# The mixer's turns and exponents on 32 rows of the array, sines ahead of exponents, first head's products in two parts of tokens

## The diff under test

Turns and exponents use 32 rows of the array for a product, and a batch alternates between two groups of rows, one for each of its two PSUM banks; high and low parts of the arguments are now separate products (14 for a batch of turns, 4 for one of exponents). The steps table has half the entries, and the constants' rows are set on chip. The sines come ahead of all exponents; ScalarE copies all eight parts of the states; the last doubling is made in two halves; the placing is divided anew; head 0's and head 1's products are made for each part of tokens, head 0's first part between the two means.

```diff
-    GROWN = (6, 4)
+    GROWN = (6, 2)
     PAIR = 2
-    FIRST_DECAYS = 2
-    ACT_TURNS, DVE_TURNS = (0, 1, 2, 3, 6, 7), (4, 5)
     QUAD = 4
-    HALVES = CHGRP // 2
-    BATCHES = NCH // HALVES
+    PLACES = [divmod(n, 4) for n in range(16)]
+    ACT_PLACES = (12, 8)
+    HALVES = ROWGRP // 2
+    BATCHES = NCH // ROWGRP
...
-        self.STEPS = sb("m_steps", [P, CHGRP, SPAN], F32R)
+        self.STEPS = sb("m_steps", [P, ROWGRP, SPAN], F32R)
         self.ROWS = sb("m_step_rows", [P, STEP_ROWS * P + 1], F32R)
...
     def of_batch(self, t, m):
 
-        return t[:, m * self.HALVES:(m + 1) * self.HALVES].rearrange("p h b -> p (h b)")
-
-    def place_of_turns(self, m):
-
-        return self.FIRST_DECAYS + m
-
-    def place_of_exponents(self, m):
-
-        return m if m < self.FIRST_DECAYS else self.BATCHES + m
+        g, x = m // 2, m % 2
+        return t[:, g * CHGRP:(g + 1) * CHGRP].rearrange("p (y x h) b -> p y x (h b)", y=2, x=2)[:, :, x]
 
...
-    def gpsimd(self, pool):
+        return self.core.PS[:, b:b + 2]
+
+    def gpsimd(self, pool, stream):
         core = self.core
-        pool.dma_start(self.STEPS[:, :, :], self.steps).then_inc(self.steps_in, 16)
-        pool.dma_start(self.ROWS[:, :], self.step_rows).then_inc(self.rows_in, 16)
+        rows = self.ROWS[:, :].bitcast(F32)
+        pool.memset(rows[:, 0:P:2], 0.25 / ROWGRP).then_inc(self.rows_set, 1)
+        pool.memset(rows[:, 1:P:2], 0.0).then_inc(self.rows_set, 1)
+        pool.memset(rows[:, P:2 * P], ROUND / ROWGRP).then_inc(self.rows_set, 1)
+        pool.memset(rows[:, 2 * P:3 * P], -ROUND / ROWGRP).then_inc(self.rows_set, 1)
+        pool.memset(rows[:, 3 * P:], 1.0).then_inc(self.rows_set, 1)
         pool.memset(core.EPS[:, :], EPS).then_inc(core.mean_set, 1)
         pool.memset(core.MEAN_W[:, :], 1.0 / D).then_inc(core.mean_set, 1)
-
-    def both(self, t, rows):
-
-        return wide(t[rows].rearrange("p (g n) -> p g n", g=2)[:, :, :, None], [P // 2, 2, NST, 2])
-
-    def part(self, t, rows, j):
-
-        return t[rows, :, j].rearrange("p g (n r) -> p g n r", r=2)
-
-    def highs(self, act, t, source, done):
-        for j in range(2):
-            own = slice(j * CHGRP, (j + 1) * CHGRP)
-            last = act.copy(self.part(t, own, j), self.both(source, own))
-        last.then_inc(done, 1)
-
-    def lows(self, dve, t, source, highs, done):
+        pool.wait_ge(self.loaded, 16)
+        stream.bring_early_high(pool, stream.WHOLE)
+        pool.dma_start(self.STEPS[:, :, :], self.steps).then_inc(self.steps_in, 16)
+        for u in range(stream.WHOLE + 1, stream.READY):
+            stream.bring_early_high(pool, u)
+        stream.bring_early_lows(pool)
+
+    def both(self, t):
+
+        return wide(t.rearrange("p (g n) -> p g n", g=2)[:, :, :, None], [P, 2, NST, 2])
+
+    def part(self, t, n):
+
+        return t[:, n].rearrange("p g (n r) -> p g n r", r=2)
+
+    def high(self, act, t, source, done):
+        act.copy(self.part(t, 0), self.both(source)).then_inc(done, 1)
+
+    def low(self, dve, t, source, highs, done):
         dve.wait_ge(highs, 1)
-        for j in range(2):
-            own, other = slice(j * CHGRP, (j + 1) * CHGRP), slice((1 - j) * CHGRP, (2 - j) * CHGRP)
-            last = dve.tensor_tensor(self.part(t, other, j), self.both(source, own), self.part(t, own, j).bitcast(F32), ALU.subtract)
-        last.then_inc(done, 1)
+        dve.tensor_tensor(self.part(t, 1), self.both(source), self.part(t, 0).bitcast(F32), ALU.subtract).then_inc(done, 1)
 
...
-        self.lows(dve, self.DECAY, self.DR, self.decay_highs, self.decay_lows)
-        self.lows(dve, self.TURN[:, 0], ANG[:, self.ONE], self.turn_highs, self.turn_lows)
+        self.low(dve, self.TURN[:, 0], ANG[:, self.ONE], self.turn_highs, self.turn_lows)
...
+        self.low(dve, self.DECAY, DR, self.decay_highs, self.decay_lows)
...
             if k == self.LAST:
-                dve.tensor_tensor(self.X[:, 0, :, :, :, 0], wr, pr, ALU.mult)
-                dve.tensor_tensor(self.X[:, 1, :, :, :, 0], wi, pi, ALU.mult)
-                dve.tensor_tensor(self.X[:, 0, :, :, :, 1], wi, pr, ALU.mult)
-                dve.tensor_tensor(self.X[:, 1, :, :, :, 1], wr, wide(as_g(Q1)[:, :, None, :], s), ALU.mult).then_inc(self.levels, 1)
+                s[2] = n // 2
+                for a in (slice(0, n // 2), slice(n // 2, n)):
+                    dve.tensor_tensor(self.X[:, 0, :, a, :, 0], wr[:, :, a], wide(as_g(self.PR[:, k])[:, :, None, :], s), ALU.mult)
+                    dve.tensor_tensor(self.X[:, 1, :, a, :, 0], wi[:, :, a], wide(as_g(self.PI[:, k])[:, :, None, :], s), ALU.mult)
+                    dve.tensor_tensor(self.X[:, 0, :, a, :, 1], wi[:, :, a], wide(as_g(self.PR[:, k])[:, :, None, :], s), ALU.mult)
+                    dve.tensor_tensor(self.X[:, 1, :, a, :, 1], wr[:, :, a], wide(as_g(Q1)[:, :, None, :], s), ALU.mult).then_inc(self.levels, 1)
...
-        self.turn_in(dve, dve.tensor_copy, self.DVE_TURNS, self.u_dve)
         for g in range(NGRP):
             self.multiply(dve, g)
-        self.place(dve, dve.tensor_copy, 0, range(self.QUAD // 2, self.QUAD), self.mixed_dve)
-
-    def turn_in(self, eng, copy, ns, done):
+        self.place(dve, dve.tensor_copy, 0, self.PLACES[self.ACT_PLACES[0]:], self.mixed_dve)
+
+    def turn_in(self, act, ns):
 
         for n in ns:
             g, a0 = n % 2, 4 * (n // 2)
-            eng.wait_ge(self.u_turned, n + 1)
-            copy(self.U[:, g * P:(g + 1) * P, a0:a0 + 4],
-                 self.core.PS[:, self.TURN_BANKS[n % 2]].rearrange("p (a h) -> p h a", a=4)).then_inc(done, 1)
-
-    def place(self, eng, copy, half, channels, done):
+            act.wait_ge(self.u_turned, n + 1)
+            act.copy(self.U[:, g * P:(g + 1) * P, a0:a0 + 4],
+                     self.core.PS[:, self.TURN_BANKS[n % 2]].rearrange("p (a h) -> p h a", a=4)).then_inc(self.u_in, 1)
+
+    def place(self, eng, copy, half, places, done):
 
         eng.wait_ge(self.grown, half + 1)
         b = self.GROWN[half]
         rows = self.core.PS[:, b:b + 2].rearrange("p b n -> p (b n)").rearrange("p (s e q j) -> p j e q s", e=self.PAIR, q=DC, j=4)
-        for i in channels:
+        for i, j in places:
             c = slice(half * NCH // 2 + i, (half + 1) * NCH // 2, self.QUAD)
-            for j in range(4):
-                last = copy(self.core.HT[32 * j:32 * j + 32, :, c], rows[32 * i:32 * i + 32, j, i % self.PAIR])
-        last.then_inc(done, 1)
+            last = copy(self.core.HT[32 * j:32 * j + 32, :, c], rows[32 * i:32 * i + 32, j, i % self.PAIR])
+            if (i, j) == places[-1] and done is not None:
+                last.then_inc(done, 1)
 
...
+        stream.early_negative(act, stream.WHOLE)
         act.wait_ge(self.args, 2)
-        self.highs(act, self.DECAY, self.DR, self.decay_highs)
+        self.high(act, self.DECAY, self.DR[:, :], self.decay_highs)
         act.wait_ge(self.args, 3)
-        self.highs(act, self.TURN[:, 0], self.ANG[:, self.ONE], self.turn_highs)
+        self.high(act, self.TURN[:, 0], self.ANG[:, self.ONE], self.turn_highs)
...
-        decays((0, 1))
...
-        for u in range(stream.WHOLE, stream.READY):
-            rotations((u - stream.WHOLE,))
+        rotations((0, 1))
+        for u in range(stream.WHOLE + 1, stream.READY):
             stream.early_negative(act, u)
-        rotations((3, 4))
-        turn_in((0, 1))
+            rotations((u - stream.WHOLE + 1,))
+        rotations((4,))
+        self.turn_in(act, (0, 1))
         rotations((5, 6))
-        turn_in((2, 3))
+        self.turn_in(act, (2, 3))
         rotations((7,))
-        decays(range(2, 6))
-        turn_in((6, 7))
-        decays((6, 7))
-        self.place(act, act.copy, 0, range(self.QUAD // 2), self.mixed_act)
+        decays((0, 1))
+        self.turn_in(act, (4, 5))
+        decays((2, 3))
+        self.turn_in(act, (6, 7))
+        decays(range(4, self.BATCHES))
+        self.place(act, act.copy, 0, self.PLACES[:self.ACT_PLACES[0]], self.mixed_act)
...
-        const = lambda n: self.ROWS[:, n * P:(n + 1) * P]
-        ones = wide(self.ROWS[:, STEP_ROWS * P:], [P, BANK])
+        const = lambda n, rows: self.ROWS[rows, n * P:(n + 1) * P]
+        ones = lambda rows: wide(self.ROWS[rows, STEP_ROWS * P:], [ROWGRP, BANK])
 
         def wait_pair(n):
 
             before = n - self.PAIRS
-            if before >= self.BATCHES + self.FIRST_DECAYS:
+            if before >= self.BATCHES:
                 pe.wait_ge(self.decays, before - self.BATCHES + 1)
-            elif before >= self.FIRST_DECAYS:
-                pe.wait_ge(self.rotations, before - self.FIRST_DECAYS + 1)
             elif before >= 0:
-                pe.wait_ge(self.decays, before + 1)
-
-        def products(n, batch, weights):
-
-            bank, c = 2 * (n % self.PAIRS), self.HALVES * (batch % 2)
-            for x in range(2):
```

(177 more changed lines are left out.)

2 lines of the change are left out of this document (removed).

## The program it belongs to

```
H, N, L = 256, 64, 512                       # tokens of an image, states, features
w = -exp(log_w_real) + 1j * w_imag; dtA = w * exp(log_dt)
h = 2 * Re( sum_n C * (exp(dtA) - 1) / w * exp(dtA * arange(L)) )     # the mixer: [256, 512]
h = concat([cls_tok, h])                     # 257 tokens
h = h + attention(layernorm(h))              # 16 heads of 128
h = h + experts(layernorm(h))                # product keys, 4096 experts of rank one
```

## The kernel as it stood

| what | value |
|---|---|
| time, 3 runs | 322.18 us (322.09 to 322.79) |
| the profiled execution | 322.66 us |
| its span, slowest core | 320.6 us (320.8 for the core whose rows are shown below) |
| span over the cores, granted TensorE clock | 319.7 to 320.8 us, 0.977 to 0.989 |
| busy over the span | TensorE 93%, VectorE 74%, ScalarE 67%, GpSimd 18% |
| DMA | 47.44 MB, mean 148 GB/s |

### One profiled run, no edit

How to read it: one execution, slowest core, us unless ns; L and a number is a source line. 1 busy time by engine, 2 the same in 40 slices (tenths; PEclk the granted TensorE clock), 3 DMA queues, 4 the chain that set the end, 5 groups by cost and what they waited for, 6 DMA issues and landing times.

```text
span 320.6 us, 7471 instructions; the slowest of 8 cores (319.7 to 320.8 us)
## 1 busy us (share of the span) xinstructions
PE 299.2 (93%) x2322; PEld 278.5 (87%) x2322; DVE 236.6 (74%) x543; ACT 214.7 (67%) x557; POOL 56.9 (18%) x86
## 2 busy tenths in 40 slices
PE   4699996999999999988999989999999999998993
PEld 4688786989899999888999989999999999986893
DVE  3979798666866666636657577699999989888362
ACT  1597767467688877545765155998999988981200
POOL 4012006200332333101120000203533512000000
PEclk9989999888999999999999999999999999999998
DMA  7949200664799999905798400406799989422301
GB/s 190 312 157 158 41 2 4 134 206 131 207 241 263 237 245 271 272 3 152 177 238 218 140 3 0 131 2 122 148 245 235 207 198 164 114 85 67 131 2 66
DMA packets 18582, 47.44 MB, mean 148 GB/s; under 512 B 2032, under 2 KB 3312, under 8 KB 18416
## 3 DMA queue, kind: packets, MB, share of 16 engines
q0 software_dynamic: 10368, 21.17, 33.5%
q1 hardware_dynamic: 8176, 25.79, 24.7%
HBM read 46.43 MB, written 0.53 MB: 146 GB/s over the span
## 4 chain that ended last, share of the span: by engine, by line
PE 78%; DVE 11%; issue 5%; ACT 3%; DMA 1%; DVEq 0%; ACTq 0%
PE psum L95 46%; PE psum L1292 14%; PE psum L1311 4%; PE psum L610 2%; DVE tokens L523 2%; PE psum L712 2%; DVE m_z L374 2%; PE psum L1069 1%; PE psum L607 1%; PE psum L614 1%; PE psum L605 1%; PE psum L1256 1%; DMA m_inputs<-mix 1%; DVE w_low L206 1%; ACT e_v L1373 1%
## 5 line engine op out<-in xcount | busy, mean ns | idle before, releaser
L1373 ACT ACTIVATE e_v<-e_second,e_first 128x128 f32<-128x128 f32 x224 | 68.7, 396 | 0.0
L1292 PE MATMUL psum<-e_w,w_raw 128*128 128x258 f32 x224 | 53.4, 381 | 0.0
L95 PE MATMUL psum<-x_high,w_high 128*128 128x258 f32 x176 | 51.2, 291 | 1.1 <-DVE w_low L206 1.1
L247 POOL DMA_DIRECT2D d_low<-down_rows x32 | 28.1, 878 | 132.8 <-ACT d_low L241 130.5
L1463 DVE SCALAR_TENSOR_TENSOR e_v<-e_v,e_tau 128x512 f32<-128x512 f32 x64 | 46.4, 746 | 6.9 <-ACT e_v L1373 6.6
L95 PE MATMUL psum<-x_low,w_high 128*128 128x258 f32 x176 | 50.3, 286 | 0.0
L95 PE MATMUL psum<-x_high,w_low 128*128 128x258 f32 x176 | 50.1, 285 | 0.0
L206 DVE TENSOR_TENSOR w_low<-w_raw,w_high 128x1024 fp32r<-128x1024 f32 x31 | 37.9, 1225 | 16.2 <-ACT w_high L201 16.2
L201 ACT CAST w_high<-w_raw 128x1024 fp32r<-128x1024 f32 x31 | 32.5, 1051 | 22.3 <-DMA w_raw<-weights 13.1
L1292 PEld LDWEIGHTS psum<-e_w,w_raw 128*128 128x128 f32 x224 | 40.4, 190 | 4.6
L95 PE MATMUL psum<-x_high,d_high 128*128 128x258 f32 x128 | 39.9, 311 | 0.0
(11 more groups left out here) (239 smaller groups left out, 666.6 us busy)
## 6 DMA issues: line engine op xcount, KB each, us to landing
w_raw<-weights SPq DMA_DIRECT2D x47, 512.0 KB, 5.4
d_high<-down_rows POOLq DMA_DIRECT2D x32, 256.0 KB, 6.5
d_low<-down_rows POOLq DMA_DIRECT2D x32, 256.0 KB, 6.2
w_high<-weights POOLq DMA_DIRECT2D x3, 512.0 KB, 7.9
w_low<-weights POOLq DMA_DIRECT2D x3, 512.0 KB, 7.3
m_steps<-steps POOLq DMA_DIRECT2D x1, 1024.0 KB, 7.8
out<-tokens SPq DMA_DIRECT2D x4, 129.0 KB, 2.6
m_inputs<-mix SPq DMA_DIRECT2D x1, 259.0 KB, 3.1
```

The lines of the kernel that those rows point to most:

```text
L95: last = pe.matmul(out, w, v, start=start and n == 1, stop=stop and n == 3 * len(terms))
L247: pool.dma_start(self.L[:, c % self.SLOTS], self.source[c], accum_op=ALU.add).then_inc(self.lows[c % self.IN_FLIGHT], 16)
L1292: last = pe.matmul(o, stream.raw(u, part, f), self.WF[:, c % self.WS], start=start, stop=stop)
L1373: made = act.activation(self.V[:, i % self.VS, h, r], self.S2[:, y * KH + h], ACT.Identity, bias=self.S1[:, y * KH + h, rg * self.RG + r:r ...
```

## On the chip

The edit cost 4.2% of the run time.

| | before | after |
|---|---|---|
| time, 4 runs each | 322.49 us (322.09 to 323.41) | 336.35 us (335.79 to 336.57) |
| ratio | 1 | 1.042, interval 1.040 to 1.044: slower |
| span of the profiled execution | 320.8 us | 334.9 us |
| mean granted TensorE clock, by core | 0.977 to 0.989 | 0.931 to 0.948 |

The account below looks back on a forecast made before the run. Three engines were taken to be late in turn around the change, with TensorE near full behind it. A second centring 1.1 us earlier plus 0.3 us from the clock gave 322.2 - 1.4 = 320.8 us, range 318.0 to 323.8.

Parts of the forecast that it names:

- Two groups of 32 rows run side by side: Turn batches in the mixer: with two row groups overlapping, fourteen products cost about 1.7 us a batch, before 2.2.
- products one after another at 3.1 us a batch: Strongest rival, turn batches: row groups don't overlap, the last three batches delay ScalarE, time near 326 us; slower overall 0.24.
- The head start: Early mixer: rotations from 17.3 us, 3 us earlier, and the doubling of levels some 2.4 us earlier.
- late steps or a late weight unit: Smaller rival, early mixer: steps or first weight unit land late and hold ScalarE's queue; no size or separate chance given.
- a possible gain of 0.3 us behind the growing: Mean and variance products: a better clock there may add 0.3 us to the gain.
- The last quarter of the growing takes 1.9 us: TensorE's growing of the blocks: its last quarter starts at once and ends at 50.4 us instead of 51.3.
- the last exponent: ScalarE in the mixer: idle about 4 us for TensorE's results, its last exponent ends near 46.0 us, before 45.1.
- The last multiply ends at 48.4 us, as before: VectorE's multiplies ahead of the growing: the last ends at 48.4 us, unchanged, so 3 us of early gain are spent.
- Head 0's first part fills TensorE's wait: Behind the growing: the first head's first part was to occupy TensorE while it waits; no separate size given.
- a second centring at 56.0 us: Behind the growing: second centring near 56.0 us, a gain of 1.1 us, helped by 12 VectorE copies instead of 16.

## Looking back

### Why the prediction was wrong

The main cause of the measured outcome is TensorE's clock. The change shortens TensorE's work in the mixer and makes it wait for the other engines; at 18 to 24 us, on all eight cores, its granted clock goes from 1.00 (2.4 GHz) to 0.50 (1.2 GHz), and it is at half for most of the time until 66 to 72 us. The growing of the blocks takes 13.9 us instead of 7.7 on the slowest core. With additional products of 128 rows in the waits, thrown away, the clock was at 1.00 from 22 to 56 us on all cores, and the first head's keys (the last operation ahead of its scores, median of the cores) came at 70.1 us instead of 77.2 (65.6 in the kernel before), though TensorE had 8.6 us more to do. So at least 7.1 of the 11.6 us by which the change's keys are late are the clock. That kernel's two quickest executions took 327.25 and 329.32 us, 1.014 and 1.021 times the kernel before instead of 1.042 (all four: 327.25 to 346.66 us); in the profiled one the core that was at 1.00 in every stretch from 12 to 72 us had a span of 321.8 us, against 330.6 to 334.9 for the cores of the change.

- **Two groups of 32 rows run side by side: right, and better than estimated.** 1.7 us were forecast for a batch of turns of fourteen products. In the trace batches 3 and 4 run from 17.51 to 20.36 us, 28 products in 2.85 us or 0.10 us each, where a 128-row product took 0.22; a batch costs 1.4 us. On two groups alone a product takes 0.11 us (four from 19.27 to 19.70 us). The rest is an overlap that was not forecast: neighbouring batches in different groups of rows run at once for half their products (fourteen from 14.39 to 15.18 us, 0.06 us each). The rival that was named, products one after another at 3.1 us a batch, did not occur. The Trainium skill, TensorE: Matmul & The Clock Gate, section "Measured speedup vs the span model", gives 3.07 times for four groups of 32 rows at 512 columns. The factor of 2 for two groups is in line with it; in that overlap, with four groups, it was near 4 (0.22 against 0.06 us).
- **The head start: right, and larger.** Rotations were forecast for 17.3 us and began at 16.3; the first transposes were forecast 2.4 us earlier and came 3.8 us earlier (23.59 against 27.35 us). The named rival, late steps or a late weight unit, cost little: TensorE waited 0.7 to 1.6 us for the steps on four cores and not on the slowest one, and the rotations began at 16.3 to 16.6 us on all.
- **The step that failed: every later term was taken at the full clock.** The sum chained rows of the kernel before, which had 1.00 from 19 us to the end of the growing on every core, into a kernel in which TensorE waits 1.25 us and then 3.22 us ahead of 24 us. The prediction looked at the clock only as a possible gain of 0.3 us behind the growing. "The last quarter of the growing takes 1.9 us" was 3.5 (a quarter of 13.9; and 48.4 + 1.9 is 50.3, not the 50.4 of the sum, which changes nothing), and the last exponent, forecast to end at 46.0 us, ended at 50.6, as ScalarE waited 2.71 us and 2.71 us for turns, and 3.04 us for an exponent, from a TensorE at half the clock.
- **The order of the exponents was undervalued too.** "The last multiply ends at 48.4 us, as before": with all other parts of before and only the new order it ended at 51.1 us, as the last transposes waited 2.26 us for a copy queued behind two exponents; the clock then fell at 38 to 46 us on five of eight cores. That part alone makes head 0's keys 3.4 us late. On two cores that held the clock until 58 us the last multiply was 2.1 and 2.4 us late all the same: more than half of this loss is the waits themselves.
- **"Head 0's first part fills TensorE's wait": wrong.** The forecast was a second centring at 56.0 us, 1.1 us early. With the new placing and the divided products alone it came 2.3 us late (58.7 against 56.4), and the keys 1.9 us late. After its idle stretch TensorE does the 16 products in 3.56 us at half the clock (2.02 at the full one), and the second mean stands behind them though its tokens are in.
- **The 32-row products are the largest part.** Alone they make head 0's keys 4.9 us late. Together the three parts alone give 1.9 + 3.4 + 4.9 = 10.2 us of the 11.6 us by which the median core of the change is late; the rest is taken for interaction. The sum is rough, as the keys of two of these runs reach into a stretch in which their chip granted 0.81; at the second centring, ahead of it, the three give 2.3 + 3.5 + 4.7 = 10.5 of 12.3 us.

Why the clock goes down and stays there takes two observations. Idle stretches bring it down: in the stretch from 16 to 24 us all eight cores of the change lost the clock, and none lost it there when the waits were filled, also when they were filled with 32-row products. And what TensorE then does decides whether it comes back. With 32-row products alone changed, cores that fell at 15 us had it back only from 42 us, after 26.5 busy us of 27 on the one that was read, where 128-row products brought it back in 3 us.

But 32-row products as such do not keep it down. With additional 32-row products in the waits of the change, three cores that fell at 14.0 to 14.4 us had the clock back after 3.3 to 3.4 us. There the additional products and overlapping batches kept all four groups of rows in use: 28 products at half the clock in 0.11 us each, against 0.21 us where two groups are in use. In the kernel that stayed at half from 15 to 42 us, two groups were in use for most of the time that its 32-row products took, and the clock came back at the end of sixteen 128-row transposes in a row. So what differs between the stretches ahead of a rise and those without one is the part of the array in use at a time. That this is the cause rests on these comparisons; no run changed it alone. The growing (64 columns of the array for a product) is a further case: at 1.00 it kept the clock for its 7.7 us, at 0.50 it did not bring it back in 13.9 busy us.

The Trainium skill, TensorE: Matmul & The Clock Gate, section "What's actually happening", says that the gate follows how busy TensorE has been. The falls after idle stretches agree; the 27 us at half the clock, 26.5 of them busy, do not, so the measurement decides. Why five cores fell at 42 us with additional 32-row products and three didn't, in one program with nearly the same busy times, stays open. So does whether the change with all its batches on four groups would have kept the clock: that wasn't tried.

### What to carry to other kernels

Before TensorE's work in a stage is shortened, ask what it will do in the time it gains: if it waits, its clock is a term of the sum, and what comes next costs up to double, here 6.2 us in the growing, whose products the change left as they were. Products on part of the array are faster at the full clock (0.10 against 0.22 us). But on two groups of 32 rows for most of the time they left a fallen clock down for 27 us, while with all four groups in use it was back in 3.4 us. So put them where TensorE is kept busy and the clock is up, and read the granted clock of the stretch behind them. A wait in a queue is only filled for nothing if the filler is surely done when the wait ends; the same 16 products fitted at 2.02 us and blocked at 3.56.

### Not expected

- The busy shares hide the clock well: every engine's busy share in the page changed by 1 to 4 points between the kernels, while the span grew by 14 us. Only the granted clock by stretch (or the PEclk row of the page) and the durations of equal groups (13.87 against 7.66 us) show it.
- On another chip, where each part of the change was run alone, the kernel before took 336.28 us and was granted about 0.90 on average in all its runs but for two cores of one, while the kernel with the new tail alone (the new placing, and head 0's products divided by tokens), run beside it, took 323.65 us and was granted 0.99 to 1.00 in all four. A core of the run with the new order of the mixer alone, and one of the run with the new tail alone, in the attention:

```profile
72.00:225.00 153.00, 149.58 (x1086) 141.89 (x1086) 92.04 (x218) 92.37 (x226) 22.75 (x32) 0.81 0.60 157
```

```profile
72.00:225.00 153.00, 147.93 (x1204) 140.73 (x1203) 104.73 (x247) 106.72 (x281) 26.16 (x37) 1.00 0.61 161
```

  In 153 us the first does 1,086 products, the second 1,204. The Trainium skill, TensorE: Matmul & The Clock Gate, section "Seeing it yourself", tells of a peak-current limiter that takes a die to 13/16 of the clock, 0.81, once three of its cores do dense products. The 0.81 agrees. That it comes whenever three cores do dense products does not: in the profiled execution with the new tail alone all eight cores had 1.00 in this stretch with TensorE busy for 148 of 153 us, so the measurement decides. In the profiled executions the 0.81 came only in kernels with the old tail, for 8 to 18 us from 66 to 68 us on in the kernel before and until 230 to 234 us with the new order alone and with the 32-row products alone, and in none of the five with the new tail. Two cores of another run of the kernel with additional 128-row products had a mean of 0.90, so the new tail does not rule it out; what triggers it stays open, and the change itself did not run on that chip, so its ratio there is unknown.
